# Order of matmuls in the weight products of a graph network kernel, and a copy that starts after the first node tile

## What was changed

Inside each third of a product, all matmuls with high column parts now come before those with low ones, and the low part is waited for only ahead of its own. In the last third tile 0 gets all its matmuls before tile 1, and `first_tile_done` is raised between them. ScalarE copies tile 0 at that signal; after the last matmul it copies one half of tile 1 and VectorE the other. Where a result is formed in tile steps (`al`, `msg2`, `agg2`, `out`, the parts of `qg`, `hg` and `msgB`), the step of tile 0 waits for the same signal. Turned results wait for tile 0 alone ahead of tile 0's transposes. The same tile order is given to the relation sums that finish `root`, and the type products wait for the low part only ahead of its matmuls.

```diff
+PRODUCTS = [n for n in JOBS if ends_with(n) or n.endswith(".root")]
+TAKES = [n for n in PRODUCTS if not n.startswith("qg") and n not in ("a.hg", "b.hg", "a.al", "b.al", "msgB", "msg2", "agg2", "out")]
...
+        first_tile_done = sem("first_tile_done")
+        first_tile_took = sem("first_tile_took")
...
+        def first_ready(eng, name):
+
+            eng.wait_ge(first_tile_done, PRODUCTS.index(name) + 1)
...
-            def take(name, dst, func=ACT.Copy, t=0):
+            def take(name, dst, func=ACT.Copy):
+                first_ready(act, name)
+                act.activation(two(dst[:, 0]), rows(job(name), 0), func).then_inc(first_tile_took, 1)
                 ready(act, name)
-                act.activation(two(dst), rows(job(name), t), func).then_inc(act_took, 1)
+                act.activation(dst[:, 1, 0:HALF], rows(job(name), 1)[:, 0], func).then_inc(act_took, 1)
...
-                ready(act, name)
                 if at > 0:
                     act.wait_ge(hi_stored, 16 * at)
                 for t in range(NT):
+                    (first_ready, ready)[t](act, name)
                     ins = act.activation(two(ghi[:, t]), rows(job(name), t), ACT.Copy)
...
-                    take(f"{L_}.rel{k}", xr[:, k, 0])
+                    take(f"{L_}.rel{k}", xr[:, k])
...
-            def take(name, dst, relu=False, t=1):
+            def take(name, dst, relu=False):
                 ready(dve, name)
                 if relu:
-                    ins = dve.tensor_scalar(two(dst), rows(job(name), t), 0.0, None, ALU.max)
+                    ins = dve.tensor_scalar(dst[:, 1, HALF:D], rows(job(name), 1)[:, 1], 0.0, None, ALU.max)
                 else:
-                    ins = dve.tensor_copy(two(dst), rows(job(name), t))
+                    ins = dve.tensor_copy(dst[:, 1, HALF:D], rows(job(name), 1)[:, 1])
...
-                ready(dve, L_ + ".al")
                 wait_taken(dve, L_ + ".al1")
                 for t in range(NT):
+                    (first_ready, ready)[t](dve, L_ + ".al")
                     ins = dve.tensor_tensor(two(tmp[:, t]), rows(job(L_ + ".al"), t), two(tmp[:, t]), ALU.add)
...
-            ready(dve, "msg2")
             for t in range(NT):
+                (first_ready, ready)[t](dve, "msg2")
                 dve.scalar_tensor_tensor(two(tmp[:, t]), two(b2row), sew[:, t:t + 1], rows(job("msg2"), t), ALU.mult, ALU.add).then_inc(rows_here, 1)
...
-            ready(dve, "out")
             for t in range(NT):
+                (first_ready, ready)[t](dve, "out")
                 ins = dve.tensor_tensor(two(tmp[:, t]), rows(job("out"), t), two(xin[:, t]), ALU.add)
...
                     pe.wait_ge(w_lo, PIECES * u + i + 1)
-                    for kk in range(2):
-                        hi, lo = cols_of(i, kk)
-                        k = 2 * i + kk
-                        for t in range(NT):
-                            o = [rows(j, t)[:, h, :] for h in range(2)]
-                            for part, (lhs, ws) in enumerate(((hi, (whi, wlo)), (lo, (whi,)))):
-                                for wn, w in enumerate(ws):
-                                    for h in range(2):
-                                        first = start and k == 0 and part == 0 and wn == 0
-                                        last = stop and k == KB - 1 and part == 1
-                                        ins = pe.matmul(o[h], lhs[:, t * P:(t + 1) * P], w[:, i, kk, h * HALF:(h + 1) * HALF],
-                                                        start=first, stop=last)
+                    tiles = [(0,), (1,)] if stop and i == PIECES - 1 else [(0, 1)]
+                    for some in tiles:
+                        for part, ws in enumerate(((whi, wlo), (whi,))):
+                            for kk in range(2):
+                                cols = cols_of(i, kk, part)
+                                k = 2 * i + kk
+                                for t in some:
+                                    for wn, w in enumerate(ws):
+                                        for h in range(2):
+                                            first = start and k == 0 and part == 0 and wn == 0
+                                            last = stop and k == KB - 1 and part == 1
+                                            ins = pe.matmul(rows(j, t)[:, h, :], cols[:, t * P:(t + 1) * P], w[:, i, kk, h * HALF:(h + 1) * HALF],
+                                                            start=first, stop=last)
+                        if some == (0,):
+                            ins.then_inc(first_tile_done, 1)
                     ins.then_inc(w_used, 1)
 
             def turned(name):
                 n = turn(name)
 
-                def cols_of(i, kk):
+                def cols_of(i, kk, part):
                     if kk == 0:
-                        pe.wait_ge(t_lo, 3 * n + i + 1)
-                    return thi[:, n % 2, 2 * i + kk], tlo[:, n % 2, 2 * i + kk]
+                        pe.wait_ge((t_hi, t_lo)[part], 3 * n + i + 1)
+                    return (thi, tlo)[part][:, n % 2, 2 * i + kk]
                 return cols_of
...
                 if name in PARTNER:
 
-                    pe.wait_ge((act_took, dve_took)[t], taken(PARTNER[name], t))
+                    if name == "agg":
+                        pe.wait_ge((act_took, dve_took)[t], taken("edges", t))
+                    elif t == 0:
+                        pe.wait_ge(first_tile_took, TAKES.index(PARTNER[name]) + 1)
+                    else:
+                        wait_taken(pe, PARTNER[name])
...
-                    for st in range(NT):
-                        for dt in range(NT):
-                            for h in range(2):
-                                ins = pe.matmul(rows(job(name), dt)[:, h, :], norm[:, st, k * N + dt * P:k * N + (dt + 1) * P],
-                                                xr[:, k, st, h * HALF:(h + 1) * HALF], start=False, stop=k == NREL - 1 and st == NT - 1)
+                    for st, dt in ((0, 0), (0, 1), (1, 0), (1, 1)) if k < NREL - 1 else ((0, 0), (1, 0), (0, 1), (1, 1)):
+                        for h in range(2):
+                            ins = pe.matmul(rows(job(name), dt)[:, h, :], norm[:, st, k * N + dt * P:k * N + (dt + 1) * P],
+                                            xr[:, k, st, h * HALF:(h + 1) * HALF], start=False, stop=k == NREL - 1 and st == NT - 1)
+                        if k == NREL - 1 and (st, dt) == (1, 0):
+                            ins.then_inc(first_tile_done, 1)
...
-                def of_type(i, kk, t=t):
+                def of_type(i, kk, part, t=t):
                     if kk == 0:
-                        pe.wait_ge(m_here, 2 * PIECES * t + 2 * i + 2)
-                    return mhi[:, t % 2, 2 * i + kk], mlo[:, t % 2, 2 * i + kk]
+                        pe.wait_ge(m_here, 2 * PIECES * t + 2 * i + part + 1)
+                    return (mhi, mlo)[part][:, t % 2, 2 * i + kk]
                 product(unit(f"ty{t}"), "m.h", of_type, False, t == NTYPE - 1)
```

More of the change, by code:

```diff
@@ L805, in _ @@
             split_to(unit("qg0"), 2)
-            take("counts", cT[:, 0])
+            ready(act, "counts")
+            act.activation(two(cT[:, 0]), rows(job("counts"), 0), ACT.Copy).then_inc(act_took, 1)
             split_to(unit("qg1"), 0)
@@ L842, in _ @@
                 split_to(unit(L_ + ".hg"), 1)
-                take(L_ + ".root", nat[:, 0], ACT.Relu)
+                take(L_ + ".root", nat, ACT.Relu)
                 columns(L_ + ".h")
@@ L847, in _ @@
                 split_to(unit(L_ + ".al2"), 1)
-                take(L_ + ".al1", tmp[:, 0])
+                take(L_ + ".al1", tmp)
                 split_to(unit(L_ + ".al2"), 2)
@@ L901, in _ @@
                         act.activation(times, times, ACT.Ln).then_inc(log_here, 1)
-                    take(f"{name}.{k}", xr[:, k, 0])
+                    take(f"{name}.{k}", xr[:, k])
                     if k:
@@ L964, in _ @@
                 split_to(unit(f"ty{t}") + 1, 1)
-            take("m.h", nat[:, 0])
+            take("m.h", nat)
             columns("m.h")
             split_to(unit("msgB"), 1)
-            take("msgA", tmp[:, 0])
+            take("msgA", tmp)
             split_to(unit("msg2"), 1)
-            ready(act, "msgB")
             for t in range(NT):
+                (first_ready, ready)[t](act, "msgB")
                 for u in range(2):
@@ L995, in _ @@
             split_to(unit("agg2"), 1)
-            take("agg1", tmp[:, 0])
+            take("agg1", tmp)
             columns("agg1")
@@ L1110, in _ @@
             split_to(unit("qg0"), 2)
-            take("counts", cT[:, 1])
+            ready(dve, "counts")
+            dve.tensor_copy(two(cT[:, 1]), rows(job("counts"), 1)).then_inc(dve_took, 1)
             dve.wait_ge(ty_here, 16)
@@ L1141, in _ @@
                     split_to(unit(f"{L_}.rel{k}") + 1, 1)
-                    take(f"{L_}.rel{k}", xr[:, k, 1])
```

(17 more changed lines are left out.)

## The program it belongs to

```python
h = relu(layernorm(x)); x = x + L0(h)   # two relational convolutions, a query gate behind each
h = relu(layernorm(x)); x = x + L1(h)   # two attention layers, one relation
h = relu(layernorm(x)); x = x + L2(h)   # two attention layers, three relations
h = relu(layernorm(x)); x = L3(h)       # typed message passing:

all_h = einsum('ni,tio->tno', h, W_type)                  # six 768x768 weights
h = all_h[node_type] + b_type[node_type]
m = relu(concat(h[row], h[col]) @ msg_W1 + msg_b1) @ msg_W2 + msg_b2
m = m * sigmoid(relu(edge_attr @ edge_W1 + edge_b1) @ edge_W2 + edge_b2)
agg = segment_sum(m, col)
h = h + relu(agg @ agg_W1 + agg_b1) @ agg_W2 + agg_b2
h = layernorm(h @ out_W + out_b + x) * ln_g + ln_b
```

## The kernel as it stood

| what | value |
|---|---|
| time, median of 3 (lowest to highest) | 1185.08 us (1184.36 to 1188.08) |
| the profiled execution's own time | 1186.47 us |
| span of its profile | 1184.4 us |
| mean granted TensorE clock in it | 0.975 of full speed |
| TensorE busy | 1058.7 us, 89% |
| VectorE busy | 782.3 us, 66% |
| ScalarE busy | 544.0 us, 46% |
| chain that ended last: PE / DVE / ACT | 62% / 27% / 3% |
| of it in the products' matmuls (L1526) | 34% |

### Its profile

How to read it: one execution, slowest core, us unless ns; L and a number is a source line. 1 busy time by engine, 2 the same in 40 slices (tenths; PEclk the granted TensorE clock), 3 DMA queues, 4 the chain that set the end, 5 groups by cost and what they waited for, 6 DMA issues and landing times.

```text
span 1184.4 us, 16340 instructions
## 1 busy us (share of the span) xinstructions
PE 1058.7 (89%) x5988; PEld 843.0 (71%) x5988; DVE 782.3 (66%) x1096; ACT 544.0 (46%) x542; POOL 189.3 (16%) x183
## 2 busy tenths in 40 slices
PE   5778999999979998999878699999979997999895
PEld 3448997654469976544767497898679995666795
DVE  7997642799954427999675463644176657888455
ACT  2235332788833327888332243733223345555331
POOL 2330000000000000000000187720010015554000
PEclk9999999999998999999999999899989999999998
DMA  6418471645243626453421143024296657888330
GB/s 195 148 29 288 137 230 62 187 116 134 73 153 127 208 73 187 111 133 78 156 101 41 62 153 95 3 95 159 6 46 236 200 192 233 278 280 287 110 107 27
DMA packets 74819, 163.87 MB, mean 138 GB/s; under 512 B 26274, under 2 KB 32240, under 8 KB 74608
## 3 DMA queue, kind: packets, MB, share of 16 engines
q1 hardware_dynamic: 45472, 122.67, 33.8%
q0 software_dynamic: 8912, 33.96, 9.3%
q10 hardware_dynamic: 20368, 6.29, 3.6%
HBM read 151.75 MB, written 8.18 MB: 135 GB/s over the span
## 4 chain that ended last, share of the span: by engine, by line
PE 62%; DVE 27%; issue 3%; ACT 3%; DMA 2%; SPq 1%; POOL 0%; ACTq 0%; DVEq 0%
PE ps L1526 34%; DVE G L1170 12%; PE ps L1889 8%; DVE raw L1170 5%; PE ps L1816 3%; PE ps L1590 3%; PE ps L1663 3%; PE ps L1879 2%; PE ps L1756 2%; PE ps L1558 2%; DVE wlo L1021 1%; PE ps L1580 1%; DMA raw<-in_weights 1%; PE ps L1744 1%; DVE G L1083 1%
## 5 line engine op out<-in xcount | busy, mean ns | idle before, releaser
L1021 DVE TENSOR_TENSOR wlo<-raw,whi 128x1536 fp32r<-128x1536 f32 x108 | 189.4, 1759 | 155.9 <-ACT whi L744 154.7
L744 ACT ACTIVATE whi<-raw 128x1536 fp32r<-128x1536 f32 x108 | 160.4, 1487 | 210.9 <-PE ps L1526 186.0
L1526 PE MATMUL ps<-whi,thi 128*128 128x384 f32 x672 | 174.4, 341 | 15.8 <-DVE tlo L1035 9.0
L1526 PE MATMUL ps<-wlo,thi 128*128 128x384 f32 x672 | 172.9, 338 | 0.0
L1526 PE MATMUL ps<-whi,tlo 128*128 128x384 f32 x672 | 172.7, 338 | 0.0
L1170 DVE TENSOR_TENSOR G<-G 128x1536 f32<-128x1536 f32 x88 | 149.0, 1766 | 0.0
L1526 PEld LDWEIGHTS ps<-whi,thi 128*128 128x128 f32 x672 | 122.2, 191 | 20.3 <-issue 16.8
L864 ACT ACTIVATE G<-ps 128x1536 f32<-128x1536 f32 x88 | 123.0, 1452 | 19.8 <-PE ps L1681 19.8
L1526 PEld LDWEIGHTS ps<-whi,tlo 128*128 128x128 f32 x672 | 123.4, 191 | 0.0
L1526 PEld LDWEIGHTS ps<-wlo,thi 128*128 128x128 f32 x672 | 123.4, 191 | 0.0
L1681 PEld LDWEIGHTS ps<-R 128*128 128x128 f32 x512 | 77.8, 188 | 55.2 <-issue 32.7
(11 more groups left out here) (219 smaller groups left out, 1368.4 us busy)
## 6 DMA issues: line engine op xcount, KB each, us to landing
raw<-in_weights SPq DMA_DIRECT2D x108, 768.0 KB, 4.4
G<-in_L_gnn_query_embs SPq DMA_DIRECT2D x64, 192.0 KB, 5.1
R<-qg_parts SPq DMA_DIRECT2D x32, 192.0 KB, 4.0
R<-hg_parts SPq DMA_DIRECT2D x24, 192.0 KB, 3.1
G<-slot_dst SPq DMA_DIRECT2D x23, 192.0 KB, 4.8
G<-in_edge_attr_T SPq DMA_DIRECT2D x22, 147.0 KB
G<-in_query_T SPq DMA_DIRECT2D x2, 768.0 KB, 5.1
qg_parts<-R ACTq DMA_DIRECT2D x2, 768.0 KB, 6.5
```

Of the source, the lines that this page charges most:

```text
L744: act.activation(whi[:, p % PIECES], raw[:, p % PIECES], ACT.Copy).then_inc(w_hi, 1)
L1021: dve.tensor_tensor(wlo[:, p % PIECES], raw[:, p % PIECES], whi[:, p % PIECES], ALU.subtract).then_inc(w_lo, 1)
L1526: ins = pe.matmul(o[h], lhs[:, t * P:(t + 1) * P], w[:, i, kk, h * HALF:(h + 1) * HALF], start=first, stop=last)
```

## On the chip

The edit saved 1.6% of the run time.

The kernel after takes 1164.98 us (median of 4, 1163.95 to 1165.87) against 1184.72 us for the kernel before (median of 4): 19.7 us less, ratio 0.9842 with a 95% interval of 0.9818 to 0.9867. The predicted 1169 us was 4 us too high, and its range of 1164 to 1176 us holds the time. In the series of the last experiment, two far slower executions (one of the kernel before at 1258.27 us, one of its variant at 3648.95 us) are left out of the ratio.

The account below looks back on a forecast made before the run. TensorE was taken to bound the kernel, with a short chain between products to shorten: 8.4 + 5.7 + 2.4 = 16.5 us off 1185.1 us gives 1168.6, taken as 1169 us. Range 1164 to 1176 us.

Parts of the forecast that it names:

- the 16.5 us that the prediction added up: Whole kernel: 8.4 us at product starts, 5.7 us and 2.4 us at product ends.
- The start of a product: First third of a product needs only the high column part, hiding the low part's 0.70 us: 8.4 us in all.
- twelve starts: Eleven turned starts on the path and one like them in the type stage, 0.70 us each: 8.4 us.
- The end of a product: Behind products, tile 0 is copied while TensorE works on tile 1: 5.7 us at six ends, 2.4 us at others.
- six ends: Behind a.h, b.h, m.h, agg1, msg2 and out: 0.95 us each, 5.7 us.
- four more: Copies behind qg1 and msgB, about 0.8 us each, and two one-relation attention layers, 0.4 us each: 2.4 us.
- the 0.7 and 0.8 us put down for it: Terms per place: 0.70 us for a product start, about 0.8 us for a copy behind qg1 or msgB.
- The two one-relation attention layers: At the product ends of these two layers: 0.4 us saved each.
- What was to give nothing: No gain at the gates (late weight DMA), attention layers' VectorE (weight splits) and agg2 (split and addition ahead of copy).
- The feared side: New order makes each product matmul dearer: 8 ns on 2592 of them, 20.7 us, time 1189 us; slower given 0.02.

Follow-up runs that it names:

- the last experiment: Kernel before with two unread matmuls in the 0.65 us pause between transposes and product at two places: 1182.83 us against 1187.78 us, ratio 0.9963.

## Afterwards

### Why the prediction was right, and where it fell short

**The main cause.** The time fell because TensorE waits less between products: its idle time fell from 125.7 to 108.0 us, by 17.7 us of the 22.4 us by which the profiled span fell (1184.4 to 1162.0 us). Both halves of the change do this, and nearly add up. With the order of the column parts alone the kernel took 1174.3 us and with the early copy of tile 0 alone 1178.1 us, against 1185.9 us for the kernel before; both together took 1165.0 us against 1184.7 us. Over the last four products, where the clock was full in every trace, the first saves 2.5 us, the second 2.8 us, both 5.4 us. Idle and busy sums are only a rough measure, since TensorE can also be slow where nothing waits for it, but the chain gives the same split: groups of matmuls in it that are alike but for the clock account for 4.9 us of the 22.4 us, and 17.5 us are shorter steps between products.

The granted clock of each execution gives it once more. In two series of the kernel before, seven executions at a mean clock of 0.970 or less took 1188.5 to 1192.9 us, and the two at 0.977 took 1180.3 and 1182.2 us. The kernel after ran at 0.976 to 0.977 and took 1164.0 to 1165.9 us. At the same clock it is thus some 16 us faster (an estimate from these few executions), near the 16.5 us that the prediction added up, and the rest of the 19.7 us is clock.

**The start of a product.** The prediction took 0.70 us off twelve starts, 8.4 us, since the first third no longer waits for the low part. The mechanism held: 15 waits of 15.0 us in all for the low part are gone, and 2.9 us in 8 waits for the high part have come. It was a little too generous in three places: where bias matmuls stand ahead of the product they had filled part of the wait already, so that TensorE had idled 0.37 us and not 1.0 us ahead of the product behind `msg2`. That idle time went and the product itself became 0.2 us shorter (12.74 to 12.52 us), 0.6 us in place of 0.7 us. With this part alone the span fell by 14.2 us, of which 6 us are a higher clock at four places; the 8 us left are close to the sum of 8.4 us, so what the bias matmuls took away was small.

**The end of a product.** It took 0.95 us off six ends and 2.4 us off four more, since tile 0 is copied while tile 1 is still worked on. This held: behind `agg1` the pause between two products fell from 3.5 to 2.3 us with both parts, and at the very end one tile step of 0.97 us stands in the chain where two did. Ahead of the first convolution both ends act together: TensorE's wait there fell from 3.3 to 1.7 us, near the 0.7 and 0.8 us put down for it. The two one-relation attention layers were to give 0.4 us each, and did: from the start of the last weight splits to the relation's first matmuls it took 5.2 and then 4.8 us in the first, 4.3 and then 4.0 us in the second. That ScalarE reads PSUM while TensorE writes did not slow either: the last third still goes at 0.51 us for a pair of matmuls. The Trainium skill, "PSUM — Partial Sum Buffer", "Summary: rules for kernel authors", asks that such a read go to another bank than the matmul's; each tile has two banks of its own here, so the trace agrees with it, though no run reads a bank that is being written. The halving of tile 1's copy is the smaller part over all ends: with tile 1 copied whole by VectorE the kernel took 1167.2 us, with a span 2.6 us longer. Where a result is turned at once it counts nearly as much as the early copy: behind `agg1`, with the high parts in front each time, the pause was 3.2 us with both tiles copied after the product, 2.7 us with tile 0 copied early, 2.3 us with tile 1 in halves as well.

**What was to give nothing.** The gates, VectorE's weight splits in the attention layers and the copy behind `agg2` were to give nothing, and that nearly held. The weight DMA of 5.7 us still leads the gate's chain, VectorE's weight splits still lead the copy in the attention layer, and the pause behind the `agg2` product went from 4.7 to 4.4 us only, as it does with the order of the parts alone, since the same split and addition stand ahead of the copy. The first gate even took 0.6 us back: 5.3 us were saved when the product ahead of it began and 4.7 us when VectorE's gate work began, which now waits for a DMA of 8.45 us where a weight split stood before.

**The step that failed: the sum had no clock in it.** It came to 16.5 us of chain, close to the 17.5 us by which the chain's steps between products fell, and the whole change gave 19.7 us. The 1169 us was 4 us too high mainly because the clock of TensorE was taken as fixed. At three places the kernel before ran product matmuls at 1.2 GHz: 72 matmuls took 14.3 us where 12.7 is the full rate, 216 took 40.3 where 37.7 is, 144 took 27.2 where 25.2 is, 6.2 us in all. In the kernel after they took 12.7, 38.5 and 25.7 us, 1.3 us over. Filling such pauses of the kernel before with matmuls that nobody reads, and changing nothing else, gave 1179.5 us against 1185.9 us. So the clock is a second, smaller cause, worth some 5 us in these two traces. Elsewhere low stretches moved about with no net gain: ten filler matmuls, whose results nobody reads, took 2.0 us ahead of one turning before and 3.5 us after, twelve small matmuls 4.2 and 2.7 us.

**How the change raised the clock.** It did not only shorten the work; it joined it. In the kernel before the transposes ran at 1.2 GHz, TensorE paused 0.65 us for the low part, and the product then ran another four us at 1.2 GHz. With no pause it was back at 2.4 GHz within two. Two matmuls put into that pause at two places of the kernel before, with no wait made shorter, took 40.3 us to 38.8 us and 27.2 us to 25.6 us, and the kernel to 1182.8 us from 1187.8 us. The first of the three places is of another kind: there a wait of 3.3 us ahead of a product was followed by a fall of the clock inside it, to a mean of 0.71 over its first 3 us, and behind the wait of 1.7 us in the kernel after it stayed at 1.00. Why it fell there was tested only by filling the wait: with 14 matmuls in it the product took 12.7 us in place of 14.3 us. The Trainium skill, "TensorE: Matmul & The Clock Gate", "What's actually happening", says that the clock has two states, 1.2 and 2.4 GHz, and that activity releases the throttle; the granted clock here is 0.50 or 1.00 in the middle of every low and every full stretch, with values between only at their ends, so the trace agrees.

**The feared side.** That the new order makes each matmul dearer did not happen: a product between two others takes 12.48 us before, after, and with either part alone. The single parts scatter more (1172.3 to 1179.6 us and 1172.9 to 1181.4 us) than the whole change (1164.0 to 1165.9 us), and that goes with the clock: with the order of the parts alone the two executions at a granted clock of 0.969 took 1179.4 and 1179.6 us and the four at 0.973 to 0.978 took 1172.3 to 1175.0 us; with the early copy alone the three at 0.969 to 0.971 took 1179.1 to 1181.4 us and the three at 0.975 to 0.978 took 1172.9 to 1177.1 us. What stays open is why the clock falls in some executions and not in others, as only one of each kernel was traced.

### What to carry to other kernels

Where an operand is made in two parts by two engines, put the work that needs only the first part in front, and wait for the second at its first use; where an output has two tiles, finish one early, so that its copy and the next step's start lie under the other's matmuls. Read the saving at each place from the pause between products, and ask what filled the pause already (bias matmuls) or which other engine is late anyway (weight splits). Then add the clock: look for products that take longer than their neighbours and for the pause ahead of them, since closing a pause of 0.65 us was worth over twice its own length here.

### What the runs showed of the hardware that was not expected

A pause of 0.65 us between transposes and product, both at 1.2 GHz, kept the following product at 1.2 GHz for four us in place of less than two: 1.5 us for 216 matmuls and 1.7 us for 144, won back by two matmuls in the pause. The other way round, a copy out of PSUM in the midst of a product cost TensorE nothing that the traces show: a pair of matmuls took 0.51 us beside it as elsewhere.

The spread between executions of one kernel, up to 11 us, goes with the mean granted clock of the execution: the kernel before took 1182.2 us at 0.977 and 1192.9 us at 0.965 in one series.
